# One block for QKV and attention: fused stages, reused memory, an earlier split of wo, inverse sums in two parts

### What is the reference?

```python
q = jnp.einsum('btc,hcd->bhtd', x, Wq) + bq[None, :, None, :]
k = jnp.einsum('btc,hcd->bhtd', x, Wk) + bk[None, :, None, :]
v = jnp.einsum('btc,hcd->bhtd', x, Wv) + bv[None, :, None, :]
scores = jnp.einsum('bhtd,bhsd->bhts', q, k) * scale
...
probs = jax.nn.softmax(scores + causal, axis=-1)
y = jnp.einsum('bhts,bhsd->bhtd', probs, v)
y = y.transpose(0, 2, 1, 3).reshape(Bn, Tn, H * D)
return y @ Wo + bo
```

### Which lines change?

QKV, attention and output projection become one block. The buffers of the attention are laid out in memory that the QKV stage used: its transposed input is now grouped by 512 tokens, so that the first head's Q and K lie where the first groups lay. SyncE loads the first head's Q and K once the step that made that K has been stored, while the last QKV steps still run; the other consumers wait for the semaphores of the QKV stage that they need. The constants are made from small tiles with broadcasts rather than from tiles of 128x1024. GpSimd splits the second half of `wo` behind its second body rather than ahead of its last. In the output projection the inverse sums are split into a high and a low part, and two matmuls of the rounded type spread them where one float32 matmul did.

```diff
@@ -230,20 +231,35 @@
         v_rows = ctx.enter_context(nc.sbuf_tensor("v_rows", [P, TILES, D], F32))
         yT = nc.dram_tensor("yT", (HEADS, DH, N_TOK), F32).ap()
         all_sums = nc.dram_tensor("prob_sums", (HEADS, N_TOK), F32).ap()
-        norm_and_project(nc, x_in, x_res, x_loaded, ident, w, b_qk, b_v, bo, qk, v_rows)
+        HALF, HB = T // 2, TB // 2
+        sem = semaphores(ctx, nc)
+        block = ctx.enter_context(nc.Block())
+        sems = norm_and_project(nc, block, sem, x_in, x_res, x_loaded, ident, w, b_qk, b_v, bo, qk, v_rows)
         sb = lambda n, s, dt=F32: ctx.enter_context(nc.sbuf_tensor(n, s, dt))
-        wo_hi, wo_lo = sb("wo_hi", [P, KD, D], F32R), sb("wo_lo", [P, KD, D], F32R)
+        heads_of = lambda n: sb(n, [P, 2, BATCH, HALF], F32R)
+        q_0, k_0, k_1 = heads_of("q_st0"), heads_of("k_st0"), heads_of("k_st1")
+        wo_hi = sb("wo_hi", [P, KD, D], F32R)
+        q_1, q_2 = heads_of("q_st1"), heads_of("q_st2")
+        y_st, max_cols = sb("y_st", [P, T]), sb("max_cols", [P, HB, P], F32R)
+        mask, mask_T, ident_bf = sb("causal_mask", [P, HALF], BF16), sb("causal_mask_T", [P, P], BF16), sb("ident_bf", [P, P], BF16)
+        marks = sb("row_marks", [P, 3])
+        wo_lo = sb("wo_lo", [P, KD, D], F32R)
+        probs = [[sb(f"probs{a}{b}", [P, HALF]) for b in range(4)] for a in range(BATCH)]
+        raw_wo, v_pair = sb("raw_wo", [P, KD // 2, D]), [sb(f"v_pair{b}", [P, TILES, DH + 1]) for b in range(2)]
+        ident_r, neg_max, both_max, warm = sb("ident_r", [P, P], F32R), sb("neg_max", [P, BATCH, TB, 2]), sb("both_max", [P, BATCH, HB, 2]), sb("exp_warm", [P, 1])
...
         raw = [sb(f"e_raw_gu{x}", [P, W_GU]) for x in range(2)], [sb(f"e_raw_dn{x}", [P, W_RAW - W_GU]) for x in range(2)]
...
         wo_split = sem("wo_split")
-        attend(nc, block, sem, qk, v_rows, yT, all_sums, w_raw, w_split, raw, parts, wo, wo_hi, wo_lo, wo_split)
...
+        attend(nc, block, sem, sems, qk, v_rows, yT, all_sums, w_raw, w_split, raw, parts, wo, wo_hi, wo_lo, wo_split, [q_0, q_1, q_2], [k_0, k_1],
+               v_pair, probs, y_st, raw_wo, neg_max, both_max, max_cols, ident, ident_r, ident_bf, mask, mask_T, marks, warm)
+        output_projection(nc, block, sem, x_res, ident, yT, all_sums, wo_hi, wo_lo, wo_split, in_chunk, in_head, of_head, [q_0, q_1, k_0], probs)
...
+Projected = namedtuple("Projected", "lo_done v_added hi_stored lo_stored stores k_sem k_count first_free all_done store_last")
+
+
+def norm_and_project(nc, block, sem, x_in, x_res, x_loaded, ident, w, b_qk, b_v, bo, qk, v_rows):
...
+        def store_hi(sp, n):
+            sp.wait_ge(hi_done, n + 1)
+            sp.dma_start(home(n, 0), hi[:, n % BUFS, :].bitcast(F32)).then_inc(hi_stored[n % BUFS], 16)
 
         @block.sync
         def _(sp):
@@ -312,11 +331,8 @@
             load_x(3)
             load_w(2)
             sp.dma_start(bias_o[:, :], bo.partition_broadcast(P)).then_inc(bias_o_loaded, 16)
-            for n in range(len(STEPS)):
-                sp.wait_ge(hi_done, n + 1)
-                sp.dma_start(home(n, 0), hi[:, n % BUFS, :].bitcast(F32)).then_inc(hi_stored[n % BUFS], 16)
-            for b in range(BUFS):
-                sp.wait_ge(hi_stored[b], 16 * len(range(b, len(STEPS), BUFS)))
+            for n in range(LAST):
+                store_hi(sp, n)
 
         @block.gpsimd
         def _(pool):
@@ -331,8 +347,6 @@
                 pool.dma_start(home(n, 1), lo[:, n % BUFS, :].bitcast(F32)).then_inc(lo_stored[n % BUFS], 16)
                 if n < KD:
                     split_w(2 * KD + n)
-            for b in range(BUFS):
-                pool.wait_ge(lo_stored[b], 16 * len(range(b, len(STEPS), BUFS)))
 
         @block.tensor
         def _(pe):
@@ -491,9 +505,13 @@
                     nc.vector.tensor_tensor(x_res[:, n - MT, :], x_res[:, n - MT, :], bias_o[:, :], ALU.add)
                 if n % V_EVERY == V_EVERY - 1:
                     add_v(n // V_EVERY)
-
-
-def attend(nc, block, sem, qk, v_rows, yT, all_sums, w_raw, w_split, raw, parts_of, wo, wo_hi, wo_lo, wo_split):
+        stores = [16 * len(range(b, len(STEPS), BUFS)) for b in range(BUFS)]
+        first_k = STEPS.index((GROUPS - 1, MT // 2))
+    return Projected(lo_done, v_added, hi_stored, lo_stored, stores, first_k % BUFS, 16 * (first_k // BUFS + 1), len(STEPS) - PS + 1, len(STEPS), lambda sp: store_hi(sp, LAST))
+
+
+def attend(nc, block, sem, projected, qk, v_rows, yT, all_sums, w_raw, w_split, raw, parts_of, wo, wo_hi, wo_lo, wo_split, q_st, k_st,
+           v_pair, probs, y_st, raw_wo, neg_max, both_max, max_cols, ident, ident_r, ident_bf, mask, mask_T, marks, warm):
 
     E = 2
     BODIES = HEADS // E
@@ -548,24 +555,25 @@
 
         @block.gpsimd
         def _(pool):
-            for t, value in ((mask, 0.0), (mask_T, 0.0), (ident, 0.0), (y_st, 1.0)):
-                pool.memset(t[:, :], value).then_inc(consts, 1)
+            pool.memset(mask[:, :], 0.0).then_inc(masked, 1)
+            pool.memset(mask_T[:, :], 0.0).then_inc(masked, 1)
+            pool.memset(marks[:, :BATCH], 1.0).then_inc(masked, 1)
+            pool.memset(marks[:, BATCH:], 0.0).then_inc(masked, 1)
+            pool.wait_ge(masked, 4)
+            pool.affine_select(out=mask[:, HALF - P:], in_=mask[:, HALF - P:], compare_op=ALU.is_ge, fill=NEG,
+                               base=0, pattern=[[-1, P]], channel_multiplier=1).then_inc(masked, 1)
+            pool.affine_select(out=mask_T[:, :], in_=mask_T[:, :], compare_op=ALU.is_ge, fill=NEG,
+                               base=0, pattern=[[1, P]], channel_multiplier=-1).then_inc(masked, 1)
+            pool.affine_select(out=marks[:, 0:1], in_=marks[:, 0:1], compare_op=ALU.is_ge, fill=0.0,
+                               base=K_QK + 1, pattern=[[0, 1]], channel_multiplier=-1).then_inc(masked, 1)
+            pool.affine_select(out=marks[:, 1:2], in_=marks[:, 1:2], compare_op=ALU.is_ge, fill=0.0,
+                               base=-K_QK - 2, pattern=[[0, 1]], channel_multiplier=1).then_inc(masked, 1)
+            pool.wait_ge(projected.v_added, TILES)
             for b in range(E):
-                pool.memset(v_pair[b][:, :, DH:], 1.0).then_inc(consts, 1)
-            pool.memset(raw_gu[0][:, :T], 0.0).then_inc(consts, 1)
-            pool.memset(raw_gu[1][:, :T], 1.0).then_inc(consts, 1)
-            pool.wait_ge(consts, 6 + E)
-            pool.affine_select(out=y_st[:, :], in_=y_st[:, :], compare_op=ALU.is_ge, fill=0.0,
-                               base=K_QK + 1, pattern=[[0, T]], channel_multiplier=-1).then_inc(consts, 1)
-            pool.affine_select(out=raw_gu[1][:, :T], in_=raw_gu[1][:, :T], compare_op=ALU.is_ge, fill=0.0,
-                               base=-K_QK - 2, pattern=[[0, T]], channel_multiplier=1).then_inc(consts, 1)
-            pool.affine_select(out=mask[:, HALF - P:], in_=mask[:, HALF - P:], compare_op=ALU.is_ge, fill=NEG,
-                               base=0, pattern=[[-1, P]], channel_multiplier=1).then_inc(consts, 1)
-            pool.affine_select(out=mask_T[:, :], in_=mask_T[:, :], compare_op=ALU.is_ge, fill=NEG,
-                               base=0, pattern=[[1, P]], channel_multiplier=-1).then_inc(consts, 1)
-            pool.affine_select(out=ident[:, :], in_=ident[:, :], compare_op=ALU.not_equal, fill=1.0,
-                               base=0, pattern=[[-1, P]], channel_multiplier=1).then_inc(consts, 1)
-            pool.wait_ge(consts, CONSTS)
+                pool.memset(v_pair[b][:, :, DH:], 1.0).then_inc(ones_made, 1)
+            for b, count in enumerate(projected.stores):
+                pool.wait_ge(projected.hi_stored[b], count)
+                pool.wait_ge(projected.lo_stored[b], count)
             start = lambda it, e: isinstance(it, int) and it == 0 and e == 0
@@ -636,9 +644,10 @@
                 load_dn(x, x)
             body(0, False)
             split_wo(0)
-            with pool.Fori(1, BODIES - 1) as it:
+            body(1, False)
+            split_wo(1)
+            with pool.Fori(2, BODIES - 1) as it:
                 body(it, False)
-            split_wo(1)
             body(BODIES - 1, True)
             for x in range(2):
                 pool.wait_ge(gu_stored[x], 16 * HEADS)
@@ -671,14 +680,21 @@
 
             for half in range(2):
                 sp.sem_inc(y_stored[half], 64)
+            sp.wait_ge(projected.hi_stored[projected.k_sem], projected.k_count)
+            sp.wait_ge(projected.lo_stored[projected.k_sem], projected.k_count)
             for half in range(2):
                 load_q(0, half)
                 load_k(0, half)
+            projected.store_last(sp)
             for half in range(2):
                 load_q(1, half)
                 load_k(1, half)
             for half in range(2):
                 load_q(2, half)
+            for b, count in enumerate(projected.stores):
+                sp.wait_ge(projected.hi_stored[b], count)
```

(102 more changed lines are left out.)

### What did one profiled run look like?

How to read it: one execution, slowest core, us unless ns; L and a number is a source line. 1 busy time by engine, 2 the same in 40 slices (tenths; PEclk the granted TensorE clock), 3 DMA queues, 4 the chain that set the end, 5 groups by cost and what they waited for, 6 DMA issues and landing times. The chain is left out here.

```text
span 2503.8 us, 45812 instructions
## 1 busy us (share of the span) xinstructions
PE 2290.3 (91%) x12486; PEld 1751.4 (70%) x12488; DVE 1470.8 (59%) x3446; ACT 976.9 (39%) x2220; POOL 1086.8 (43%) x979
## 2 busy tenths in 40 slices
PE   7968999988649999999999599999899998999998
PEld 5854455546439899999889378887766664788886
DVE  6436676644575555555555457999066666655554
ACT  3114566651454444444444332222265553312111
POOL 3127887888016666666667211111176662000000
PEclk9988999998759999999999799999999999999999
DMA  5459999988549999999998724456498841000001
GB/s 183 124 149 319 340 365 357 365 315 311 205 135 237 273 285 256 265 272 278 254 255 154 200 84 154 172 176 197 140 261 192 201 101 38 13 26 25 25 10 68
DMA packets 256541, 487.08 MB, mean 195 GB/s; under 512 B 32369, under 2 KB 149489, under 8 KB 246674
## 3 DMA queue, kind: packets, MB, share of 16 engines
q1 hardware_dynamic: 190418, 267.84, 35.1%
q0 software_dynamic: 62976, 212.42, 30.1%
q10 hardware_dynamic: 3024, 5.29, 0.6%
HBM read 588.77 MB, written 198.66 MB: 314 GB/s over the span
## 5 line engine op out<-in xcount | busy, mean ns | idle before, releaser
L1468 PE MATMUL m_ps_u<-m_ring,m_xT_hi 128*128 x1280 | 369.7, 350 | 0.3 <-DVE m_xT_lo L1580 0.3
L1436 POOL DMA_INDIRECT expert_sum<-x_res,token_of x160 | 256.0, 1600 | 180.0 <-DMA expert_sum<-x_res,token_of 79.1
L1468 PEld LDWEIGHTS m_ps_u<-m_ring,m_xT_hi 128*128 128x128 f32 x1280 | 236.0, 189 | 1.2 <-issue 0.7
L817 ACT ACTIVATE probs<-ps_c 128x512 f32<-128x512 f32 (+3 forms) x384 | 176.8, 491 | 145.6 <-PE ps_c L747 103.1
L1429 POOL DMA_INDIRECT m_xg<-x_rows,token_of x160 | 173.6, 1085 | 100.9 <-issue 91.7
L1468 PE MATMUL m_ps_u<-m_ring,m_xT_lo 128*128 x640 | 216.6, 338 | 0.0
L1915 PE MATMUL s_ps<-s_x_hi,s_w_hi 128*128 128x512 f32 x512 | 200.5, 392 | 3.4 <-POOL s_w_lo L1885 3.4
L1915 PE MATMUL s_ps<-s_x_lo,s_w_hi 128*128 128x512 f32 x512 | 199.9, 390 | 0.0
L1915 PE MATMUL s_ps<-s_x_hi,s_w_lo 128*128 128x512 f32 x512 | 199.8, 390 | 0.0
L2684 DVE TENSOR_TENSOR x_res<-f_ps_o,x_res 128x512 f32<-128x512 f32 x176 | 109.3, 684 | 143.4 <-PE f_ps_o L2577 143.4
L717 PE MATMUL ps_r<-k_st,q_st 96*128 96x512 f32 (+3 forms) x384 | 156.2, 418 | 36.2 <-DVEq L843 21.1
(11 more groups left out here) (364 smaller groups left out, 5685.6 us busy)
## 6 DMA issues: line engine op xcount, KB each, us to landing
m_ring<-w_split SPq DMA_DIRECT2D x160, 1536.0 KB
m_ring<-w_split SPq DMA_DIRECT2D x160, 768.0 KB
w_split<-e_gu_parts POOLq DMA_DIRECT2D x32, 1536.0 KB
proj<-s_out SPq DMA_DIRECT2D x32, 1024.0 KB, 3.9
e_raw_gu<-w_experts POOLq DMA_DIRECT2D x32, 768.0 KB
w_split<-e_dn_parts POOLq DMA_DIRECT2D x32, 768.0 KB
e_raw_dn<-w_experts POOLq DMA_DIRECT2D x32, 512.0 KB
q_st<-q_parts SPq DMA_DIRECT2D x32, 256.0 KB, 7.0
```

Source lines behind the costliest of these rows:

```text
L817: nc.scalar.activation(probs[a][j % RING][:, :width], ps_c[(j * BATCH + a) % BUFS][:, :width], ACT.Exp, scale=SCALE).then_inc(exp_done, 1)
L1436: pool.indirect_dma_start(acc[j % 2], rows_at(j), y[j % TURNS], None, bounds_check=PADDED - 1, oob_is_err=True, compute_op=ALU.add).then_i ...
L1468: last = nc.tensor.matmul(ps_u[b % 2][:, :W_UP], x[b % 2][:, k, :], ring[:, first + k * GU_ROW:][:, bass.ds(place, W_UP)], start=(n == 0), ...
```

### How fast was the old version?

| | |
|---|---|
| time, median of 3 runs | 2508.57 us (2508.19 to 2514.39) |
| profiled execution, its own time | 2505.34 us |
| profiled execution, span | 2503.8 us |
| mean granted clock of TensorE | 0.952 |
| PE busy | 2290.3 us (91%) |
| DVE busy | 1470.8 us (59%) |
| ACT busy | 976.9 us (39%) |
| POOL busy | 1086.8 us (43%) |

### What was predicted before the run?

The start of GpSimd's expert stream was taken to set the gain, through the attention's gate and its last stores: TensorE's 15 + 3 + 5 = 23 us, cut to 20 by those stores. Predicted 2487 us, range 2477 to 2497.

### Did it help?

About level: a run takes 0.45% less time than it did.

The changed kernel took 2502.53 us (median of 17 runs, 2494.01 to 2509.38) against 2514.19 us (17 runs) before: a ratio of 0.9955, 95% interval 0.9943 to 0.9968, so 11.7 us less and about half of what was forecast. The span of its profiled execution is 2501.0 us. The two profiled spans differ by only 2.8 us because the part behind the fused block, whose instructions are the same, took 1872.8 us here and 1863.2 before; over the eight profiles of this study it took 1862.5 to 1875.8 us. So the change is read at the end of its block, by the next layer norm's first transpose: 640.63 us before, 628.22 after, 12.4 us earlier.

The account below looks back on a forecast made before the run.

Parts of the forecast that it names:

- 15 us for the stream: Attention's gate, where K loads wait for GpSimd's first wo split: opens about 15 us earlier because GpSimd's expert stream begins earlier.
- 3 for the early split of `wo`: Before the output projection: TensorE's 5.21 us wait for wo's second half goes, inverse sums bind instead, about 3 us won.
- 5 for the spread of the inverse sums: Output projection: the spread, from 580.65 to about 581.5, costs half, 0.4 us less in each of 13 steps, 5 us.
- 3 off at the end: Block's end: GpSimd's last expert stores, moved by 15 us, end at 616 and cut the gain from 23 to 20 us.
- TensorE's 21 us gap: Between last QKV matmul and first row scores: 21.12 us idle goes, row scores begin some 18 us earlier, without setting the gain.
- the start of the stream: GpSimd's first expert load, behind the last QKV stores: issued at 165 to 167 us, an estimate, against 181.63 before.
- who ends the block: Block's end: before, GpSimd's stores end near 631 us, TensorE near 636, both estimates; after, the stores limit the gain.
- The forecast's rival: Heads' loads slow the expert stream, so the block ends as late as before: 2508 us; within 0.3% given 0.04.

### Why half the gain came

**The main cause.** The fused block ends 12.4 us earlier (read at the next layer norm's first transpose, 628.22 us against 640.63) and not 20, because GpSimd's stream of expert weights (load, split into parts, store, for 32 experts) began its first split only 5.9 us earlier, at 187.10 us against 193.03, where the forecast had the stream 15 us earlier. Both ways to the block's end hang on that start.

TensorE's way passes a gate: SyncE holds back the K loads of the fourth head until GpSimd, behind its first experts, has split the first half of `wo`. The gate opened 7.7 us earlier and TensorE's last product of the attention came 6.1 us earlier; the output projection behind it is 8.5 us shorter. The stream's own way: its last store is issued 7.9 us earlier and now sets the block's end, which takes 2.2 us off TensorE's 14.6. So the forecast's sum, 15 us for the stream, 3 for the early split of `wo`, 5 for the spread of the inverse sums and 3 off at the end, came out as 6.1 + 4.0 + 4.5 - 2.2 = 12.4 us: the miss is in the first term.

From its first split to the issue of its last store the stream took 429 to 433 us in all eight profiles, whatever TensorE did. With the gate taken away, TensorE's last product with `wo` came 17 us earlier and the block ended no earlier (629.70 us against 628.22). Where, besides, the stream was begun 13.3 us later, the end moved by 16.4. With the loads of the second and third head held back until the first expert load had landed, the first split came 7.0 us earlier and the end 2.6, with TensorE's way ending the block; no run shows that an even earlier stream would bring all of the 20 us.

**Right in kind, short in size: the gap goes, and this is not the gain.** The forecast said that TensorE's 21 us gap before the attention would go, that row scores would begin 18 us earlier, and that this head start would be lost at the gate. They began 11.6 us earlier, as the first head's loads waited until 161.37 us for a low K store that took 11.6 us to land; TensorE's idle at the gate grew by 5.3 us, and behind it TensorE was 6.9 us ahead.

**Wrong: the start of the stream.** This step failed. The forecast knew that GpSimd waits for the last QKV stores, put the first expert load at 165 to 167 us behind them, and carried 15 us from there to the end. The load was issued at 176.06 us, 5.6 us earlier than before the change. What was left out is the time that these stores take to land. The last low part, 256 KB issued at 163.23, landed at 172.13 us by the trace's semaphore events. It took 7.3 us before the change (161.94 to 169.21), so a third of the 21 us gap was the landing of a store, and GpSimd still waits for that. The last high part was even issued behind the first head's eight loads, at 167.26, and its landing ended GpSimd's wait. With only this store put ahead of those loads, the expert load was issued 2.3 us earlier and the block's end did not move.

A second delay is no part of the miss, but could be won: from the issue of the first expert load to its split it was 11.0 us, and 11.4 before the change, with the DMA engines busy all the time from 171 to 188 us. With the loads of the second and third head held back it took 5.3 us.

The page "DMA: Bandwidth & Descriptors" of the Trainium skill says in "Issuing engines are not separate DMA queues" that transfers from all issuing engines run on the same 16 DMA engines and interleave. The trace agrees: 11.0 us beside the heads' loads, 5.3 without them. The fit that the same page of the Trainium skill has in "Anatomy of one DMA — SWDGE (gpsimd) path", about 2.0 us plus bytes over 436 GB/s, would give 2.6 us for a store of 256 KB, an estimate; 8.9 and 7.3 were measured, and the measurement decides.

**Right in size: the output projection.** Forecast were 3 us for the early split of wo and 5 us for the spread in rounded parts. From TensorE's last product of the attention to the first one with wo it is 4.0 us less, from there to the last one 4.5 us less (57.6 us to 53.2). A step takes 0.41 us less (3.67 to 3.26), 5.3 us in 13 steps. Some of that was hidden by the clock: in the projection's first 5 us the granted clock was 0.50 (1.2 GHz) in the changed kernel and 0.64 before. In three other runs, those with the last K store put ahead of the first head's loads, without the gate, and with the early split and the two-part sums put into the kernel before, it was 1.00 (2.4 GHz) from the first product with `wo` on, and the projection took 50.5 to 50.9 us. TensorE had idled for 13.4 us ahead of the projection's first matmul in the changed kernel and for 14.3 to 16.5 us in those three; why the clock differs there is open.

**Right, in part by luck: who ends the block.** The forecast had GpSimd's stores end the block and cut TensorE's gain by 3 us. They cut it by 2.2: VectorE's wait at the block's end rose from 1.16 to 3.39 us, and with only the early split of `wo` and the two-part inverse sums put into the kernel before, it was 5.50. The size owes something to luck. The forecast put the last landing of before at 631 us and TensorE's end at 636; the store landed at 627.73 and VectorE ended at 634.83, 7.1 us apart and not 5. But the next block's first VectorE instruction came 3.5 us behind a landing, where the stream ended the block, and only 1.2 us behind VectorE's end before the change, and the two misses nearly cancel.

**The forecast's rival** was that the heads' loads would slow the expert stream until it ended as late as before. It fell: from first split to last store the stream took 429.2 us, against 431.1 before.

**The time itself.** The forecast's sum of 20 us leads from 2508.57 us, the median of three runs before, to 2488.6, and 2487 was put down. The median of 17 runs before is 2514.19 us, so 5.6 of the 15.5 us between 2487 and the measured 2502.53 lie in the starting point and not in the change.

**Not shown.** Why the stream lost some of its earlier start with the last K store put ahead of the first head's loads, or with the heads' loads held back (2.0 and 2.5 us), is open; this is within the 3.5 us by which its length varied over all profiles. It was lost ahead of the first split of `wo`, whose low part began 51.9 us behind the first expert split in the changed kernel and 53.9 and 55.8 us behind it in these two.

### What carries over to other kernels?

Where a stage is joined to the next, follow each engine's first work to the last store or load that it still waits for, and take the landing times from the trace: the first consumer to start need not be the one that sets the end. If a background stream must be complete at a block's end, its first byte is the date to bring forward, so its loads belong ahead of prefetches that have slack; here that brought the block's end 2.6 us forward.

### What did the runs show of the hardware?

Stores of 256 KB in rows of 2 KB, issued by GpSimd between 135 and 164 us, took 7.1 to 11.6 us to land in the kernel before and the changed one (mean DMA share from 140 to 160 us: 0.46 in both). An expert load of 768 KB, with the heads' loads held back, landed in 5.1 us (174.88 to 179.98), and with them in 10.9 (176.06 to 186.94).

Where GpSimd's last store ended the block, VectorE began the next one 3.3 to 3.5 us behind its landing (five profiles); where VectorE's own last instruction ended it, 1.2 to 1.4 us behind that (three).
